# A two-layer kernel: ScalarE sets up Q and K, projections store by halves, rows load by groups of four heads

## The chip, the cores and the metric

The kernel runs on one core of a Trainium2 chip. The metric is the device time of one execution in microseconds (us), here the median of several runs. A core has five engines: TensorE (in profiles PE, its weight loads PEld), VectorE (DVE), ScalarE (ACT), GpSimd (POOL) and SyncE (SP); here SP and GpSimd issue the DMAs. Each engine runs its own list of instructions in order, and they wait for each other by semaphores. "Row n" of a tile is partition n of the on-chip memory.

## The reference, cut to what matters

Two transformer layers over x of 2 x 1024 x 256. Layer 0 is the one the change is about:

```python
h = _layernorm(x) * (1 + ca) + sa                 # ca, sa, ga from silu(c) @ wmod
Q, K, V = proj(Wq, bq), proj(Wk, bk), proj(Wv, bv) # y = h @ W.T + b, 16 heads of 16
Q = Q * cos + _rotate_half(Q) * sin
K = K * cos + _rotate_half(K) * sin
scores = einsum('bhqd,bhkd->bhqk', Q, K) / 4      # causal mask, then softmax
out = einsum('bhqk,bhkd->bqhd', softmax(scores), V)
x = x + ga * (out @ Wo.T + bo)
x = x + gb * ffn(h)                               # layer 0: 8 experts, the best 2 per token
```

Layer 1 has the same outline with another attention (no rotation and no softmax: the squared scores are the weights, normalised by their sum) and another feed-forward part: four blocks of 16 experts of which 8 count, which makes up the second half of the run.

## The kernel before, in words

**Precision.** Products are made exact with split operands: each fp32 matrix is kept as a high part (`fp32r`) and a low part (the difference), and three products are added (`exact`, line 1869). For the scores the parts are stacked along the partitions instead. Tile `Q` (128 partitions x 8 head pairs x 1024 tokens) and the two tiles `K[0]`, `K[1]` (in profiles KA and KB; one for each head of a pair) hold in each half of 64 partitions three blocks of 16 rows, high and low parts of one head, and two rows (`MH`, `ML` = 48, 49) with the negative maximum of each query, which the ones in K's rows add to the scores. The rest of the rows has to be 0 or 1 from the start.

**Start.** SP loads constants, x and the weights. GpSimd fills Q, KA and KB with zeros and ones (five memsets, lines 955 to 957), each behind the one before. VectorE clears small tiles, casts constants, spreads the cosines and sines (`ANGLES`, line 1561), makes the swapping matrix `TURN` (line 1565) and the statistics of x. TensorE makes the modulation (line 1880) once VectorE has reported all of `cvt`, then transposes the angles (line 2102). ScalarE splits the weights (lines 1058 to 1062), copies the table of angles (line 1188), and takes the root for the layer norm (line 1066). SP issues no store of the projections before all fills are done (`rows_init`).

**Projections.** For each of two batches, `rotate_columns` runs on four engines. There are eight parts (`UNIT_PARTS`): two chunks c of eight heads, in each Q and K, in each two halves h of 512 tokens. For one part TensorE multiplies (line 1869), ScalarE adds the bias into the staging tile `STGR` (the raw part, line 1120), TensorE swaps even and odd columns (line 1959), GpSimd multiplies by the cosines (line 913), VectorE by the sines (line 1464) and adds (line 1466), ScalarE rounds to the high part (`high`, line 1111), GpSimd subtracts (`low`, line 906). There is staging space for one chunk: Q and K, all 1024 tokens, both parts. So the raw part of chunk 1 waits until the store of the same matrix of chunk 0 has landed (`stg_out`). ScalarE's order is raw(n), high(n-2); GpSimd's is cosine(n), low(n-1). Then TensorE makes V, which ScalarE copies out (line 1130). Layer 1's `project_columns` has the same staging and the same waits, but its high part is read from the product and its low part made by VectorE, with no copy in between.

**Staging out and in.** SP stores each matrix of a chunk as one DMA of 1024 KB to `qk_mem` (`staged_out`, line 789), and loads it back into the stacked rows (`stacked_rows`, line 752): 12 DMAs for a chunk (two matrices, two heads of each pair, three blocks), each of 16 partitions x 4 head pairs x 1024 tokens, 256 KB. SP's order is: four stores of batch 0, 12 loads of batch 0's chunk 0, four stores of batch 1, 12 loads of batch 0's chunk 1. Batch 1's rows overwrite batch 0's during the attention; GpSimd issues them between its masks, one per step, in stage 2 (chunk 0) and in stage 4 (chunk 1), in layer 0 with two more that clear the maximum rows.

**Attention.** `STEPS` is one written-out order for all engines, of eight stages (`st` with g = 0 to 7): four for batch 0's groups of four heads, four for batch 1's. In a stage TensorE makes scores (line 2058), ScalarE (in layer 1 VectorE too) the exponential (line 1172), GpSimd masks the diagonal (line 946), TensorE multiplies by V (line 2070). In layer 0 each group's maxima come first: TensorE makes the products (line 1913), VectorE reduces them (line 1453), TensorE transposes the result (line 2045), SP copies it through memory into the rows MH and ML (`max_rows`, lines 811 and 815). The first group's maxima stand behind both projections; each later group's are woven into the stage before it and begin 15 steps ahead of that, so in the second half of the stage two before. They wait for the rows of their chunk (`qk_rows`).

## Time and profile before

| | |
|---|---|
| median of 3 runs | 2103.4 us (2102.47 to 2109.7) |
| the profiled execution | 2104.22 us, its span 2102.6 us |
| TensorE busy | 1804.8 us (86%) |
| VectorE, ScalarE, GpSimd busy | 1267.5 us, 612.4 us, 585.2 us |
| granted TensorE clock, mean of the span | 0.939 |
| layer 0: start, up to the root | 0 to 52 us |
| layer 0: projections, up to the first maxima | 61 to 156 us |
| layer 0: first maxima and their way into the rows | 156 to 188 us |
| layer 0: the eight stages of attention | 188 to 481 us |
| layer 1: projections | 994 to 1074 us |

A time line's row has the start, the length from the first start to the last end of what is merged in it, the engine and line, the operation, the tile written and the ones read, and in brackets the idle time before it with what ended it. An engine that is busy for long is not thereby the one that sets the end: the chain of waits, followed back from the last instruction, tells that. The granted clock is given as a share of 2.4 GHz: 1.00 is that, 0.50 is 1.2 GHz.

### The profile page before, as it was taken

Reading aid. Unit: us, or ns where it says so; the run is one execution under the profiler, and the core shown is the slowest. Engines: PE = TensorE matmul, PEld = TensorE weight load, DVE = VectorE, ACT = ScalarE, POOL = GpSimd, SP = SyncE. Lnnn points to the kernel's source line nnn. Section 1 sums busy time; section 2 is a strip of 40 time slices with the busy share of each in tenths; the row PEclk is TensorE's granted clock in tenths of the full one; section 3 lists DMA queues with packets and bytes.
Section 4 is the critical chain, followed back from the end, with each engine's and each line's share of the span. In section 5 each row is a group of like instructions: output and inputs, shape, how many; then the busy total and the mean of one; then the engine's idle time right before and its main releaser. Section 6 shows DMA issues by size and latency. Waiting matters only on the chain.

```text
span 2102.6 us, 30017 instructions
## 1 busy us (share of the span) xinstructions
PE 1804.8 (86%) x9578; PEld 1326.0 (63%) x9578; DVE 1267.5 (60%) x2993; ACT 612.4 (29%) x1072; POOL 585.2 (28%) x850
## 2 busy tenths in 40 slices
PE   2668989997189999980889996999999999999998
PEld 1445545545178998970544544688778878887886
DVE  7438767655623333338445566866676676767668
ACT  1332555564222222324446563200100020011000
...
GB/s 89 79 143 96 78 119 99 53 88 68 128 82 117 101 93 74 35 80 56 154 126 61 61 1 46 30 21 26 14 26 25 20 16 25 30 20 21 20 10 40
DMA packets 68003, 129.94 MB, mean 62 GB/s; under 512 B 8988, under 2 KB 43294, under 8 KB 65824
## 3 DMA queue, kind: packets, MB, share of 16 engines
...
## 4 chain that ended last, share of the span: by engine, by line
PE 72%; DVE 15%; DMA 4%; POOL 3%; issue 3%; ACT 3%; SPq 0%; POOLq 0%; DVEq 0%; ACTq 0%
PE PS L1869 49%; PE PS L2058 7%; PE PS L2070 6%; PE PS L1913 3%; DVE MP L1453 2%; DMA qk_mem<-STGR 2%; POOL slot_mem L989 2%; PE PS L2166 1%; DVE AC L1802 1%; DMA KB<-qk_mem 1%; ACT PR L1172 1%; PE PS L1880 1%; DVE V L1561 1%; DVE PR L1525 1%; PE PS L1917 1%
## 5 line engine op out<-in xcount | busy, mean ns | idle before, releaser
L1802 DVE SCALAR_TENSOR_TENSOR AC<-PS,WP,AC 128x256 f32<-128x256 f32 x896 | 392.9, 479 | 204.7 <-PE PS L1869 199.2
L1869 PE MATMUL PS<-EH,XH 128*128 128x512 f32 x1024 | 410.2, 401 | 0.3
L1869 PE MATMUL PS<-EH,XL 128*128 128x512 f32 x1024 | 404.6, 395 | 0.0
L1869 PE MATMUL PS<-EL,XH 128*128 128x512 f32 x1024 | 404.4, 395 | 0.0
L1172 ACT ACTIVATE PR<-PS 128x1024 f32<-128x1024 f32 (+4 forms) x448 | 274.9, 653 | 234.5 <-PE PS L2058 232.8
L946 POOL TENSOR_SCALAR_AFFINE_SELECT PR<-PR 128x128 f32<-128x128 f32 x512 | 147.8, 293 | 425.3 <-ACT PR L1172 371.0
L1037 POOL TENSOR_TENSOR EL<-ER,EH 128x1024 fp32r<-128x1024 f32 x32 | 77.4, 2418 | 639.2 <-ACT EH L1264 639.2
L1453 DVE TENSOR_REDUCE MP<-PS 128x1 f32<-128x512 f32 (+3 forms) x384 | 194.5, 553 | 86.1 <-PE PS L1913 41.5
L1869 PEld LDWEIGHTS PS<-EH,XH 128*128 128x128 f32 x1024 | 193.0, 188 | 45.8 <-DVE AC L1802 2.5
L1869 PEld LDWEIGHTS PS<-EH,XL 128*128 128x128 f32 x1024 | 193.0, 188 | 45.3
L1869 PEld LDWEIGHTS PS<-EL,XH 128*128 128x128 f32 x1024 | 193.3, 189 | 42.3
L1264 ACT ACTIVATE EH<-ER 128x1024 fp32r<-128x1024 f32 x32 | 34.0, 1061 | 535.5 <-PE PS L1869 535.5
L1869 PE MATMUL PS<-WB,XTH 128*128 x624 | 183.4, 375 | 2.2 <-DVE XTL L1697 1.2
L2070 PE MATMUL PS<-PR,V 128*17 128x512 f32 (+3 forms) x1536 | 156.8, 495 | 3.0 <-POOL PR L946 3.0
L2058 PE MATMUL PS<-Q,KA 128*128 128x512 f32 (+3 forms) x384 | 132.3, 400 | 8.1 <-DVE PR L1526 4.9
L2058 PE MATMUL PS<-Q,KB 128*128 128x512 f32 (+3 forms) x384 | 128.5, 390 | 8.6 <-ACT PR L1172 6.1
L2058 PEld LDWEIGHTS PS<-Q,KA 128*128 128x128 f32 x384 | 64.9, 192 | 106.0 <-ACT PR L1172 55.3
L1869 PEld LDWEIGHTS PS<-WB,XTH 128*128 128x128 f32 x624 | 114.3, 190 | 17.9 <-issue 2.8
L1869 PE MATMUL PS<-WB,XTL 128*128 x312 | 115.3, 369 | 0.0
L1706 DVE TENSOR_TENSOR GG<-PS,SI 128x512 f32<-128x512 f32 x78 | 48.7, 625 | 101.5 <-PE PS L1869 101.5
L1869 PE MATMUL PS<-WB,HH 128*128 x546 | 103.0, 289 | 7.3 <-issue 5.6
L1525 DVE COPY PR<-PS 128x1024 f32<-128x1024 f32 (+3 forms) x64 | 48.5, 757 | 70.6 <-PE PS L2058 70.6
...
## 6 DMA issues: line engine op xcount, KB each, us to landing
...
Q<-qk_mem SPq DMA_DIRECT2D x24, 256.0 KB, 11.4
...
```

What stands on the lines that cost most here:

```text
L946: pool.affine_select(out=diag, in_=diag, compare_op=ALU.is_ge, fill=0.0, base=0, pattern=[[1, P]], channel_multiplier=-1).then_inc(p_mask. ...
L989: pool.indirect_dma_start(slot_mem[:, :], bass.IndirectOffsetOnAxis(ap=IX[:, c, t:t + 1], axis=0), HF[:, t, :], None).then_inc(scattered, 16)
L1037: pool.tensor_tensor(EL[:, par, :, :, :], ER[:, par, :, :, :], EH[:, par, :, :, :].bitcast(F32), ALU.subtract).then_inc(er_lo, 1)
L1172: act.activation(PR[:, k % 2, j, k * P:S], src, ACT.Exp if L == 0 else ACT.Square, scale=1.0 if L else 0.25).then_inc(p_act.sem, 1)
L1453: dve.tensor_reduce(MP[:, j, i, c:c + 1], PS[:, bank[key], 0:w], AX_X, ALU.max).then_inc(max_red.sem, 1)
L1525: link(dve.tensor_copy(dst, src))
L1706: dve.tensor_tensor(GG[:, c0:c0 + w], PS[:, 2 * h + 1, 0:w], SI[:, c0:c0 + w], ALU.mult).then_inc(up_gate, 1)
L1802: dve.scalar_tensor_tensor(out=acc, in0=PS[:, 2 + t % 4, e * D:(e + 1) * D], scalar=weights[:, t, e:e + 1], in1=acc, op0=ALU.mult, op1=ALU ...
L1869: ins = pe.matmul(out_, a, w, start=first and n == 0, stop=last and n == len(pairs) - 1, skip_group_check=True)
L1913: ins = pe.matmul(PS[:, to, 0:w], Q[:, pair, i * P:(i + 1) * P], keys[:, pair, c0:c0 + w], start=True, stop=not last, skip_group_check=True)
L2058: ins = pe.matmul(PS[:, to, lo - 512 * c:512], keys[:, pair, k * P:(k + 1) * P], Q[:, pair, lo:hi], start=True, stop=True)
L2070: ins = pe.matmul(PS[32 * j:32 * j + HD + 1, 4 + c, lo - 512 * c:512], V[:, k, 4 * (g % NQ) + j, :], PR[:, k % 2, j, lo:hi], start=k == 0, ...
```

## The change

ScalarE, not GpSimd, fills Q, KA and KB, in three activations over all 128 partitions, with 0 or with a column of zeros and ones as the bias; VectorE writes that column into two spare columns of `BLK` first. The stores of the projections go by halves of 512 tokens, 512 KB each, with a semaphore for each half, and the raw part of a half waits for its own half alone. In layer 0 the orders of ScalarE and GpSimd close a chunk before the next begins: the high copies and differences of its last two parts no longer stand behind the next chunk's raw parts and cosine products. The rows are loaded by groups of four heads: 12 DMAs of 128 KB for each group, a semaphore for each group, in SP's order loads of group 0 behind batch 0's stores, of group 1 behind the stores of batch 1's chunk 0, of groups 2 and 3 behind those of its chunk 1. GpSimd issues batch 1's rows in stages 1 to 4, a group in each. Halves and groups hold for both layers. The first maxima stay where they were.

```diff
--- before.py
+++ after.py
@@ 
         sum_mm = tally("sum_mm")
         rk_ready = tally("rk_ready")
         v_mm = tally("v_mm")
-        stg_out = {what: tally(f"stg_out_{what}") for what in "qk"}
+        stg_out = {(what, h): tally(f"stg_out_{what}{h}") for what in "qk" for h in range(2)}
         sums_out = tally("sums_out")
         sums_tr = tally("sums_tr")
-        qk_rows = [[tally(f"qk_rows{b}_{n}") for n in range(2)] for b in range(B)]
+        qk_rows = [[tally(f"qk_rows{b}_{g}") for g in range(NQ)] for b in range(B)]
         x_hat = tally("x_hat")
         scaled = tally("scaled")
         h_ready = tally("h_ready")
@@ 
         ht_lo = tally("ht_lo")
         v_ready = tally("v_ready")
         v_moved = tally("v_moved")
+        rows_side = sem("rows_side")
         rows_init = sem("rows_init")
         ones_init = sem("ones_init")
         angles = sem("angles")
@@ 
             if L:
                 for what in (rk_ready, sums_out, sums_tr):
                     what.plan((L, b))
+            for g in range(NQ):
+                qk_rows[b][g].plan((L, b), 16 * (14 if (L, b) == (0, 1) else 12))
             for c in range(2):
-                qk_rows[b][c].plan((L, b), 16 * (14 if (L, b) == (0, 1) else 12))
                 for what in "qk":
-                    stg_out[what].plan((L, b, c), 16)
+                    for h in range(2):
+                        stg_out[what, h].plan((L, b, c), 16)
 
         def max_chunks(i):
 
@@ 
 
         def staging_free(eng, L, b):
             for what in "qk":
-                stg_out[what].wait(eng, (L, B - 1, 1))
+                for h in range(2):
+                    stg_out[what, h].wait(eng, (L, B - 1, 1))
             v_mm.wait(eng, (L, B - 1, TB - 1))
 
-        def stacked_rows(L, b, c):
+        def stacked_rows(L, b, g):
 
             order = [(what, h, n) for what in "qk" for h in range(2) for n in range(3)]
             if (L, b) == (0, 1):
@@ 
                 what, h, r = part
                 if what == "none":
                     row = STK * h + MH
-                    return eng.dma_start(Q[row:row + 2, 4 * c:4 * c + 4, :].bitcast(F32), slot_mem[0:8 * S // D, :].rearrange(
-                        "(p n a) d -> p n (a d)", p=2, n=4)).then_inc(qk_rows[b][c].sem, 16)
-                stg_out[what].wait(eng, (L, b, c))
-                src = qk_mem[b, c, "qk".index(what)].rearrange("(p h d) n s -> h n d p s", p=4, h=2)
-                dst = (Q if what == "q" else K[h])[STK * h + HD * r:STK * h + HD * r + HD, 4 * c:4 * c + 4, :].bitcast(F32)
+                    return eng.dma_start(Q[row:row + 2, 2 * g:2 * g + 2, :].bitcast(F32), slot_mem[0:4 * S // D, :].rearrange(
+                        "(p n a) d -> p n (a d)", p=2, n=2)).then_inc(qk_rows[b][g].sem, 16)
+                for half in range(2):
+                    stg_out[what, half].wait(eng, (L, b, g // 2))
+                src = qk_mem[b, g // 2, "qk".index(what)].rearrange("(g p h d) n s -> g h n d p s", g=2, p=2, h=2)
+                dst = (Q if what == "q" else K[h])[STK * h + HD * r:STK * h + HD * r + HD, 2 * g:2 * g + 2, :].bitcast(F32)
                 n = r // 2 if what == "q" else r % 2
-                return eng.dma_start(dst, src[h, n]).then_inc(qk_rows[b][c].sem, 16)
+                return eng.dma_start(dst, src[g % 2, h, n]).then_inc(qk_rows[b][g].sem, 16)
             return [(lambda eng, part=part: load(eng, part)) for part in order]
 
         def scores_of(key, k):
@@ 
 
             attention_loads(0)
 
-            def staged_out(L, b, c, what):
-                stg_lo.wait(sp, (L, b, c, what, 1))
-                sp.dma_start(qk_mem[b, c, "qk".index(what)],
-                             STGR[:, "qk".index(what), :, :].bitcast(F32)).then_inc(stg_out[what].sem, 16)
+            def staged_out(L, b, c):
+                for what in "qk":
+                    for h in range(2):
+                        cols = slice(512 * h, 512 * h + 512)
+                        stg_lo.wait(sp, (L, b, c, what, h))
+                        sp.dma_start(qk_mem[b, c, "qk".index(what), :, :, cols],
+                                     STGR[:, "qk".index(what), :, cols].bitcast(F32)).then_inc(stg_out[what, h].sem, 16)
 
             def staged_batches(L):
-                for b in range(B):
-                    for c in range(2):
-                        staged_out(L, b, c, "q")
-                        staged_out(L, b, c, "k")
-                    for load in stacked_rows(L, 0, b):
+
+                staged_out(L, 0, 0)
+                staged_out(L, 0, 1)
+                for g in range(NQ):
+                    for load in stacked_rows(L, 0, g):
                         load(sp)
+                    if g < 2:
+                        staged_out(L, 1, g)
 
             sp.wait_ge(zero_t, 1)
             zrows = slot_mem.rearrange("(c p r) d -> c p (r d)", p=P, r=2)
             sp.dma_start(zrows[0], no_slots).then_inc(zero_first, 16)
-            sp.wait_ge(rows_init, 5)
+            sp.wait_ge(rows_init, 3)
             staged_batches(0)
             for st in STEPS[0]:
                 if st[0] != "ms":
@@ 
                     raw = STG[what][1][:, cols].bitcast(F32)
                     rot_mm.wait(pool, (0, b, c, what, h))
                     pool.tensor_tensor(raw, raw, TABLE[:, 0, cols], ALU.mult).then_inc(turned.sem, 1)
-                    if n:
+                    if n % 4:
                         low(n - 1)
-                low(len(UNIT_PARTS) - 1)
+                    if n % 4 == 3:
+                        low(n)
 
             def mask(L, b):
 
-                loads = {2: stacked_rows(L, 1, 0), 4: stacked_rows(L, 1, 1)}
+                loads = {g + 1: stacked_rows(L, 1, g) for g in range(NQ)}
                 for st in STEPS[L]:
                     if st[0] == "move":
                         t = st[1]
@@ 
                     tile = X[:, b * TB + t, :]
                     pool.tensor_tensor(tile, tile, GT2[:, t % 2, :], ALU.add).then_inc(x_new.sem, 1)
 
-            for n, (rows, value) in enumerate(((K[0][0:STK], 1.0), (K[0][STK:P], 0.0), (Q, 0.0), (K[1][0:STK], 0.0), (K[1][STK:P], 1.0))):
-                pool.memset(rows[:, :, :].bitcast(F32), value).then_inc(rows_init, 1)
-                pool.wait_ge(rows_init, n + 1)
             pool.wait_ge(angle_tr, 2)
             pool.memset(V[:, :, :, HD:HD + 1], 1.0).then_inc(ones_init, 1)
             pool.wait_ge(table, 2)
@@ 
                     qk_mm.wait(act, u)
                     if c or b:
 
-                        stg_out[what].wait(act, (0, b, 0) if c else (0, b - 1, 1))
+                        stg_out[what, h].wait(act, (0, b, 0) if c else (0, b - 1, 1))
                     kind = 2 * "qk".index(what) + c
                     act.activation(STG[what][1][:, 512 * h:512 * h + 512].bitcast(F32), PS[:, n % 2, :], ACT.Identity,
                                    bias=BQ[:, kind:kind + 1]).then_inc(raw_ready.sem, 1)
-                    if n >= 2:
+                    if n % 4 >= 2:
                         high(n - 2)
-                high(6)
-                high(7)
+                    if n % 4 == 3:
+                        high(n - 1)
+                        high(n)
                 if b == 0:
                     act.wait_ge(ones_init, 1)
                 for t in range(TB):
@@ 
                     qk_mm.wait(act, u)
                     if c or b:
 
-                        stg_out[what].wait(act, (L, b, 0) if c else (L, b - 1, 1))
+                        stg_out[what, h].wait(act, (L, b, 0) if c else (L, b - 1, 1))
                     src = PS[:, n % 4, :]
                     act.activation(STG[what][0][:, 512 * h:512 * h + 512], src, ACT.Identity,
                                    bias=BC[:, 0:1]).then_inc(stg_hi.sem, 1)
@@ 
                 for t in range(TB):
                     output_high(L, B - 1, t)
 
+            act.wait_ge(rows_side, 4)
+            act.wait_ge(zero_t, 1)
+            for n, rows in enumerate((Q, K[0], K[1])):
+                act.activation(rows[:, :, :], no_slots[:, None, 0:1].to_broadcast([P, HN // 2, S]), ACT.Identity,
+                               bias=(BLK[:, 4 + n:5 + n] if n else 0.0)).then_inc(rows_init, 1)
             act.wait_ge(cvt, 5)
             high_weights(0)
             act.wait_ge(angle_tr, 2)
@@ 
 
             dve.sem_inc(ev_b, T)
             dve.memset(no_slots, 0.0).then_inc(zero_t, 1)
+            for h in range(2):
+                dve.memset(BLK[STK * h:STK * h + STK, 5 + h:6 + h], 1.0).then_inc(rows_side, 1)
+                dve.memset(BLK[STK * h:STK * h + STK, 6 - h:7 - h], 0.0).then_inc(rows_side, 1)
             dve.memset(PS[:, 4:6, :], 0.0).then_inc(psum_zero, 1)
             dve.memset(BZ[:, :].bitcast(F32), 0.0).then_inc(cvt, 1)
             dve.memset(BOZ[:, :].bitcast(F32), 0.0).then_inc(cvt, 1)
@@ 
 
                 _, g, i, j = st
                 pair, keys = 2 * (g % NQ) + j // 2, K[j % 2]
-                if (i, j) == (0, 0) and g % 2 == 0:
-                    qk_rows[g // NQ][g % NQ // 2].wait(pe, (L, g // NQ))
+                if (i, j) == (0, 0):
+                    qk_rows[g // NQ][g % NQ].wait(pe, (L, g // NQ))
                 for c, (c0, w) in enumerate(max_chunks(i)):
                     free((L, b) + st + (c,))
                     to = bank[(L, b) + st + (c,)]
@@ 
             def attend(L, b):
                 for st in STEPS[L]:
                     key = (L, b) + st
-                    if L == 1 and st[0] == "st" and st[2:] == (0, 0) and st[1] % 2 == 0:
-                        qk_rows[st[1] // NQ][st[1] % NQ // 2].wait(pe, (L, st[1] // NQ))
+                    if L == 1 and st[0] == "st" and st[2:] == (0, 0):
+                        qk_rows[st[1] // NQ][st[1] % NQ].wait(pe, (L, st[1] // NQ))
                     if st[0] == "ont":
                         t = st[1]
                         on_ready.wait(pe, (L, b, "otr", NQ - 1, t // 4))
```

## Rows read from the trace of the kernel before

**Rows 1.** The page, the chain that ended last, by engine.

```profile
PE 72%; DVE 15%; DMA 4%; POOL 3%; issue 3%; ACT 3%; SPq 0%; POOLq 0%; DVEq 0%; ACTq 0%
```

**Rows 2.** Time line of GpSimd, first 61 us: the last two of five fills.

```profile
22.14 14.76 POOL L956 MEMSET KB<- 64x8192 f32 x2
```

**Rows 3.** Time line of VectorE, the same stretch: a cast and two small copies.

```profile
7.93 7.02 DVE L1313 CAST BE<-CST 128x128 fp32r<-128x128 f32 x1
...
29.96 7.03 DVE L1565 COPY MOD<-CST 128x64 f32<-128x64 f32 x2
```

**Rows 4.** Time line of TensorE, the same stretch: transposes of the angles.

```profile
46.55 1.91 PE L2102 MATMUL PS<-CST,V 128*128 128x128 f32 x16
```

**Rows 5.** Time line of ScalarE, the same stretch: silu, weights, tables, root.

```profile
4.79 0.21 ACT L1052 ACTIVATE CS<-CS 128x8 f32<-128x8 f32 x1 [2.57 <-DMA CS<-in_cT]
17.59 1.48 ACT L1058 ACTIVATE WH<-PR 128x1536 fp32r<-128x1536 f32 x1 [12.60 <-DMA BLK<-in_bqkv]
...
20.24 0.40 ACT L1062 ACTIVATE BOZ<-PR 2x256 fp32r<-2x256 f32 x1
48.50 1.94 ACT L1188 ACTIVATE ON<-PS 128x1024 f32<-128x1024 f32 x2 [27.86 <-PE PS L2102]
...
51.75 0.22 ACT L1066 ACTIVATE SM<-SM 128x16 f32<-128x16 f32 x1
```

**Rows 6.** Time line of ScalarE, 61 to 190 us: raw part 4.

```profile
83.03 0.69 ACT L1120 ACTIVATE STGR<-PS,BLK 128x512 f32<-128x512 f32 x1 [6.30 <-DMA qk_mem<-STGR]
```

**Rows 7.** Chain of waits, to 260 us: two Q stores, copy of the maxima.

```profile
79.08 3.86 DMA qk_mem<-STGR
...
123.31 11.50 DMA qk_mem<-STGR
...
181.03 4.04 DMA max_rows<-MT
```

**Rows 8.** Stages 1, 2: length; busy PE, PEld, DVE, ACT, POOL; clock; DMA, GB/s.

```profile
224.20:259.90 35.70, 35.52 (x237) 19.30 (x233) 26.34 (x58) 21.31 (x34) 9.35 (x32) 1.00 0.14 50
259.90:304.70 44.80, 37.84 (x237) 20.48 (x233) 26.62 (x58) 21.53 (x34) 16.04 (x46) 0.92 0.78 137
```

**Rows 9.** Time line of all engines, 948.5 to 950.5 us: a fill and VectorE.

```profile
949.03 1.04 ACT L1252 ACTIVATE KB<-OT 128x1024 fp32r<-128x1024 f32 x1
949.03 0.49 DVE L1742 SCALAR_TENSOR_TENSOR GT<-Q,W,ON 128x256 f32<-128x256 f32 x1
```

**Rows 10.** Time line of GpSimd, 61 to 190 us: cosine 5, difference 7.

```profile
90.11 1.29 POOL L913 TENSOR_TENSOR STGR<-STGR,ON 128x512 f32<-128x512 f32 x1 [1.68 <-PE PS L1959]
...
100.22 1.29 POOL L906 TENSOR_TENSOR STGR<-STGR 128x512 fp32r<-128x512 f32 x1 [0.31 <-ACT STGR L1111]
```

**Rows 11.** DMA, 161 to 185 us: busy tenths in 40 slices, and packets.

```profile
DMA  9999999998999999999989999999999899995200
...
DMA packets 886, 2.65 MB, mean 111 GB/s; under 512 B 186, under 2 KB 250, under 8 KB 884
```

**Rows 12.** DMA issues, 187 to 700 us: count, KB each, median us to landing.

```profile
max_rows<-MT SPq DMA_DIRECT2D x7, 32.0 KB, 1.8
```

**Rows 13.** Waits, TensorE, 187 to 700 us: total us, times, longest.

```profile
PE PS L1913 <- DMA KB<-qk_mem: 9.6, 2, 6.9
```

**Rows 14.** Time line of ScalarE, layer 1: raw parts 0 and 7, both batches.

```profile
1000.75 0.67 ACT L1142 ACTIVATE STGR<-PS,BC 128x512 fp32r<-128x512 f32 x1
...
1017.62 0.69 ACT L1142 ACTIVATE STGR<-PS,BC 128x512 fp32r<-128x512 f32 x1 [1.30 <-PE PS L1869]
...
1037.80 0.67 ACT L1142 ACTIVATE STGR<-PS,BC 128x512 fp32r<-128x512 f32 x1
...
1059.11 0.69 ACT L1142 ACTIVATE STGR<-PS,BC 128x512 fp32r<-128x512 f32 x1 [1.73 <-PE PS L1869]
```

**Rows 15.** Busy time by stretch, columns as in Rows 8: clock after two pauses.

```profile
83.50:84.00 0.50, 0.23 (x1) 0.24 (x2) 0.00 (x0) 0.50 (x2) 0.00 (x0) 0.50 0.00 0
93.40:94.40 1.00, 1.00 (x3) 0.20 (x3) 0.11 (x1) 1.00 (x3) 0.73 (x1) 1.00 0.00 0
```

## The prediction

> **What bounds the kernel now.** I read four views. First the page: the chain that ended last is 72% TensorE, so an edit elsewhere pays only where that chain leaves TensorE [rows 1]. The diff touches three such places: the start, the two projections of layer 0, and the row loads that feed maxima and scores. So next I read the time line of each engine over the first 61 us. GpSimd runs five fills back to back until 36.9 us [rows 2]. VectorE shows a 128x128 cast of 7.0 us and two copies of 64 elements of 7.0 us, which end as a fill ends (14.9 and 37.0 us) [rows 3]: their length is a wait for GpSimd. Only then can TensorE make the modulation and transpose the angles, until 48.5 us [rows 4], and ScalarE the tables (to 50.4 us) and the root (to 52.0 us) [rows 5]. Third, ScalarE's time line in the projections: raw part 4 waits 6.3 us for a store of Q [rows 6]; the chain of waits shows that store at 3.9 us in batch 0 and at 11.5 us in batch 1 [rows 7], where 3 MB of row loads are ahead of it in the queue. Last, the stages of layer 0's attention: the stage that fetches rows of batch 1 takes 44.8 us, the one before it 35.7 us [rows 8].
>
> All sums are made against the profiled execution, 2104.2 us (span 2102.6 us and 1.6 us around it), which stands 0.8 us above the median of the three runs, 2103.4 us.
>
> **Part 1, the fills, step by step.** Removed: five GpSimd memsets. With them gone VectorE's casts and copies need only their own time, and the modulation has its inputs once its weights are in, at about 9 us; it and the transposes take 11.4 us (37.0 to 48.5 us [rows 3, 4]), so the angles are there at about 20.5 us. Added: three ScalarE fills of 8192 elements. The trace shows no such fill; the nearest rows are 1024 elements in 1.04 us [rows 9] and 1536 in 1.48 us [rows 5], 0.86 ns an element, so 1.48 + 6656 x 0.00086 = 7.2 us, or 7.1 us back to back. They begin after the silu at 5.0 us [rows 5] and end at 26.3 us. The high parts of the weights, queued behind them on ScalarE, take 17.6 to 20.6 us now [rows 5], 3.05 us, and end at 29.3 us; the tables add 1.94 us, table load and root 1.53 us: 32.8 us instead of 52.0 us. ScalarE is then the late one; VectorE's statistics (some 7 us after x has landed at 14 us) and TensorE's 20.5 us are hidden below it. Four tiny memsets on VectorE lie in its idle time. From the root on the order is unchanged. **Gain 19.2 us.** Bounds: 1.3 us less if a table load comes before the fills; 1.3 us more if a fill goes at 0.8 ns an element.
>
> Could a ScalarE fill hold VectorE as a GpSimd fill does? A 1024-element fill at 949.03 us runs beside a VectorE operation that starts in the same moment and takes 0.49 us [rows 9]: no. Were it otherwise, VectorE would finish with the third fill and the start would end some 7 us later, 2059 us. The Trainium skill (SBUF — State Buffer, section SBUF: two separate sides) says that VectorE and GpSimd alone share a pair of ports, and that ScalarE never waits on anyone there; the trace agrees with both halves.
>
> **Part 2, projections of layer 0.** (Times of the old run.) Now raw part 4 stands ahead of ScalarE's copies 2 and 3, and GpSimd's part 4 ahead of its difference 3, so the stores of K wait for the one of Q to land; and a whole store must land before either half is overwritten. The change ends a chunk completely first and waits by halves. Batch 0: GpSimd's difference 1 ends at 79.0 us, where the store is issued [rows 7]; part 3 follows (1.29 us [rows 10]), then VectorE's sum and ScalarE's copy (0.7 us each, as the 0.69 us of [rows 6]) to 81.7 us. Raw part 4 starts there, not at 83.0 us: its half store was issued at 76.5 us, and no row shows a half store, but it is not longer than the whole one's 3.9 us, and lands by 80.4 us. The second store wait (7.1 us before raw part 6) goes too, as K's halves land by 87 us. Then TensorE and GpSimd set the pace. From raw part 4 to GpSimd's part 5 it is 7.1 us now, at the low clock (83.03 to 90.11 us [rows 6, 10]), so 88.8 us; six GpSimd operations at 1.25 us (parts 5 to 7, differences 4 to 6) give 96.3 us, and difference 7 ends at 97.8 us instead of 101.5 us [rows 10]. **Gain 3.7 us.** Batch 1 repeats it, **3.7 us**, and its long store goes: 1.57 MB of rows are ahead of it, which at the queue's 111 GB/s [rows 11] take 14 us; issued from 98 us they are through at 112 us, 5 us before batch 1's first half store (117 us). **Gain 11.5 - 3.9 = 7.6 us.** I price a halved row load by its bytes, because the engines are busy to nine tenths and over in nearly all slices while nothing but row loads is queued [rows 11].
>
> No row here shows a row load of 128 KB. The Trainium skill (DMA: Bandwidth & Descriptors, section Measured) speaks against halving: batch to 1 MiB or more. By its fit (same page, section Anatomy of one DMA: 2.0 us and the bytes) 128 KB would be 2.3 us, an estimate; one after another that would be as long as the whole loads, which is the slower rival below.
>
> Behind batch 1's last store SP queues 24 row loads (3.1 MB, 28 us, to about 168 us); the copy of the maxima, now at 181.03 us [rows 7], comes at 166 us. It takes 4.0 us now, alone 1.8 us [rows 7, 12]. **Gain 1.0 us** of 0 to 2.2. The first maxima stay behind both projections and cost what they cost.
>
> **Part 3, row loads in the attention.** GpSimd now issues batch 1's rows in stages 2 and 4, the maxima ask for them half a stage later, and TensorE stands 6.9 and 2.7 us (9.6 us in two waits) [rows 13]. With a quarter in each of the stages 1 to 4 each group's rows come a stage before they are asked for. Stage 2 falls from 44.8 to the 35.7 us of its neighbours [rows 8], **9.1 us** (the wait, and the low clock after it: 0.92 over the stage against 1.00); stage 4 gains the wait, **2.7 us** (at most 4). The 28 added issues on GpSimd stand between masks that the products wait for. Their price is 0.48 us each (16.0 less 9.4 us of GpSimd for 14 more instructions [rows 8]); they are covered by GpSimd's idle time, since stage 2 with 14 of them has no TensorE idle time but the wait (44.8 - 37.8 = 7.0 us). Bounds 0 and 28 x 0.48 = 13 us if each made a mask late.
>
> **Part 4, layer 1.** Its fills and copies don't change. In batch 1 ScalarE waits for the Q store behind the rows; with half the rows ahead that wait is gone. In batch 0, without it, raw part 7 comes 16.87 us after raw part 0 (1000.75 to 1017.62), in batch 1 21.31 us (1037.80 to 1059.11) [rows 14]: **4.4 us**. Batch 1's last stores now queue behind the second group's rows and land at about 1068.7 us; ScalarE's first square wants them at 1070. Between nothing and 2 us is lost there; I take nothing.
>
> **Sum.** 19.2 + 3.7 + 3.7 + 7.6 + 1.0 + 9.1 + 2.7 + 4.4 = 51.4 us. 2104.2 - 51.4 = 2052.8 us, against the median 2052.0 us.
>
> **The rivals.**
> - *The clock stays high.* In batch 0 TensorE pauses 4.1 us before part 4's swap and goes on at 0.50, 1.2 GHz [rows 15]; now it would pause 2.7 us. A pause of 1.7 us (to 93.1 us) left it at 1.00, 2.4 GHz [rows 15]. So both can happen; I take the low level. At the high one GpSimd's part 5 starts at 85.7 us and the batch ends 3 us earlier: twice 2.9 us, **2046 us**.
> - *The rows are still waited for* in stages 2 and 4: 11.8 us less, **2064 us**. Against it: 14 loads take some 18 us and have a stage.
> - *Fills dearer*, or VectorE held by them: **2059 us**.
> - *The 7 us on VectorE are its own*, not a wait, and the change doesn't do what it says: no gain at the start, **2071 us**. Against it: the ends match those of the fills.
> - *The slower one: a row load costs by the DMA, not by the byte.* 12 loads of 256 KB take about 26.7 us, 2.2 us each; were a half 2.2 us too, batch 1's first store would wait again (5 us), 24 loads would hold the copy of the maxima until 214 us (43 us), and in layer 1 the last stores would land 15 us after ScalarE wants them and raw part 4 come 2 us late: 65 us lost, **2117 us**. It begins at 1.04 us a load, where 24 of them outlast the 25 us of the first maxima, and turns the sign at about 2.0 us. Against it: the engines are full now, so the time is bytes.
>
> **How the numbers follow.** Forecast 0.52 (own range 2047 to 2058), clock high 0.22, rows still late 0.08, fills dearer 0.06, VectorE slow on its own 0.04, by the DMA 0.05, mixtures 0.03. The range 2042 to 2066 us holds the first four and leaves out 2071, 2117 and the mixtures. A measurement of this kernel tells 0.5% (10.5 us) from no change. Faster 0.93, within 0.5% 0.03, slower 0.04.
>
> **What would show it.** Right: the root's end near 33 us and no VectorE cast over 1 us; the last V copy of batch 1 near 122 us, first scores near 152 us; no TensorE wait on rows of K in layer 0 and stage 2 within 0.5 us of stage 1; batch 1 of layer 1 as long as batch 0. Wrong: row loads of 128 KB landing 2 us apart, fills over 7.5 us, or a maxima copy that lands over 4 us after its issue.

## The result and the profile after

The changed kernel takes 2045.13 us (median of 4 runs, 2043.75 to 2047.24) against 2104.86 us before (median of 4, 2102.47 to 2109.7): a ratio of 0.9714, 95% interval 0.9693 to 0.9735. The profiled execution took 2043.75 us with a span of 2042.1 us; against the 2104.2 us of the profiled one before, that is 60.5 us less, where the sum said 51.4.

I went through the same views. On the page of the changed kernel, the busy times, the chain by engine and by line, and the DMA issues (count, KB each, median us to landing):

```profile
span 2042.1 us, 30347 instructions
...
PE 1791.2 (88%) x9578; PEld 1320.9 (65%) x9578; DVE 1237.9 (61%) x2997; ACT 633.1 (31%) x1075; POOL 577.5 (28%) x897
...
PE 74%; DVE 14%; ACT 4%; POOL 3%; issue 3%; DMA 1%; SPq 0%; POOLq 0%; DVEq 0%; ACTq 0%
...
qk_mem<-STGR SPq DMA_DIRECT2D x32, 512.0 KB, 3.7
```

DMA has gone from 4% to 1% of the chain [rows 1]; ScalarE is busy for 20.7 us longer, which is the fills (21.1 us by the rows below). The time lines of the start, first of VectorE, then of ScalarE:

```profile
5.05 0.22 DVE L1330 CAST BE<-CST 128x128 fp32r<-128x128 f32 x1
...
6.73 0.30 DVE L1582 COPY MOD<-CST 128x64 f32<-128x64 f32 x2
```

```profile
4.89 7.01 ACT L1196 ACTIVATE Q<-MR 128x8192 fp32r<-128x8192 f32 x1
11.81 7.11 ACT L1196 ACTIVATE KA<-MR,BLK 128x8192 fp32r<-128x8192 f32 x1
18.82 7.10 ACT L1196 ACTIVATE KB<-MR,BLK 128x8192 fp32r<-128x8192 f32 x1
25.83 1.47 ACT L1066 ACTIVATE WH<-PR 128x1536 fp32r<-128x1536 f32 x1
...
31.98 0.22 ACT L1074 ACTIVATE SM<-SM 128x16 f32<-128x16 f32 x1
```

The cast of 7.02 us and the pair of copies of 7.03 us [rows 3] last 0.22 and 0.30 us, the fills 7.0 to 7.1 us each (estimated 7.1 to 7.2), and the root ends at 32.2 us (sum: 32.8). Then the stages (columns as in Rows 8): stages 0, 1, 2, 4 and 6 of layer 0's attention.

```profile
145.00:180.60 35.60, 35.50 (x224) 19.24 (x223) 26.35 (x57) 20.80 (x33) 9.35 (x32) 0.97 0.22 80
180.60:216.30 35.70, 35.52 (x238) 19.31 (x234) 26.38 (x58) 21.28 (x34) 16.71 (x46) 1.00 0.29 97
216.30:252.00 35.70, 35.51 (x237) 19.34 (x233) 26.31 (x58) 21.28 (x34) 16.52 (x46) 1.00 0.37 123
287.80:329.60 41.80, 41.43 (x294) 25.48 (x290) 30.73 (x69) 23.52 (x41) 20.63 (x53) 1.00 0.34 111
368.20:404.00 35.80, 33.77 (x212) 17.25 (x208) 21.68 (x46) 20.70 (x34) 8.90 (x31) 0.95 0.16 58
```

Stage 2 is 35.7 us long instead of 44.8. Stage 1 now holds 14 of GpSimd's issues, whose busy time has gone from 9.35 us [rows 8] to 16.71 us, and is as long as it was. In TensorE's waits from 130 to 500 us no row of DMA is left. By stretch of the run, in both profiled executions:

| gain, us | sum | measured |
|---|---|---|
| start, to the first transposes (61.05 to 41.58) | 19.2 | 19.5 |
| projections of batch 0 (43.4 to 36.6, from there to the last V copy) | 3.7 | 6.8 |
| projections of batch 1 (51.9 to 37.4) | 11.3 | 14.4 |
| last V copy to the first scores (31.3 to 29.3) | 1.0 | 2.0 |
| stages 2 and 4 (44.8 to 35.7, 46.0 to 41.8) | 11.8 | 13.3 |
| stages 0 and 6 (36.5 to 35.6, 34.3 to 35.8) | 0 | 0.9 - 1.5 |
| rest of layer 0, up to the root of layer 1 (507.1 to 504.0) | 0 | 3.1 |
| layer 1: root to first transposes (5.5 to 7.8) | 0 | -2.3 |
| layer 1: from there to the first scores (79.9 to 77.3) | 4.4 | 2.6 |
| layer 1: stage 4 (33.2 to 31.6) | 0 | 1.6 |

Two rows of the table belong together. Just before and just behind the root of layer 1, VectorE has two operations on 16 elements that GpSimd's clearing of Q can hold (the last experiment explains it). In the kernel before, the first of them lasted 5.42 us and the second 0.17 us; now they last 1.97 and 2.49 us. So the gain of 3.1 us in the rest of layer 0 is this wait (5.42 - 1.97 = 3.4 us), and so is the loss of 2.3 us behind the root; together the two waits are 1.1 us shorter, and the remainder of the rest of layer 0 is as long as it was. The first of the two, in the kernel before:

```profile
982.58 5.42 DVE L1390 TENSOR_SCALAR SM<-MV 128x16 f32<-128x16 f32 x1
```

### The profile page after: what moved, and what is told of

It is laid out like the page before. It is cut to its first block, busy times and chain, and to the rows that moved or that the text cites. A ratio compares the mean times of both kernels' runs of the same rounds, so it can differ in the third digit from the quotient of the medians.

```text
span 2042.1 us, 30347 instructions
## 1 busy us (share of the span) xinstructions
PE 1791.2 (88%) x9578; PEld 1320.9 (65%) x9578; DVE 1237.9 (61%) x2997; ACT 633.1 (31%) x1075; POOL 577.5 (28%) x897
## 4 chain that ended last, share of the span: by engine, by line
PE 74%; DVE 14%; ACT 4%; POOL 3%; issue 3%; DMA 1%; SPq 0%; POOLq 0%; DVEq 0%; ACTq 0%
PE PS L1886 51%; PE PS L2075 7%; PE PS L2087 6%; PE PS L1930 3%; DVE MP L1470 2%; POOL slot_mem L997 2%; PE PS L2183 1%; DVE AC L1819 1%; ACT PR L1181 1%; POOL STGR L923 1%; PE PS L2002 1%; PE PS L1934 1%; PE PS L2097 1%; DVE PR L1542 1%; PE PS L1912 1%
## 5 line engine op out<-in xcount | busy, mean ns | idle before, releaser
L1470 DVE TENSOR_REDUCE MP<-PS 128x1 f32<-128x512 f32 (+3 forms) x384 | 194.3, 552 | 71.1 <-PE PS L1930 41.8
L1886 PEld LDWEIGHTS PS<-WB,HH 128*128 128x128 f32 x546 | 86.0, 193 | 9.5 <-issue 9.4
```

The source lines that it names most:

```text
L1470: dve.tensor_reduce(MP[:, j, i, c:c + 1], PS[:, bank[key], 0:w], AX_X, ALU.max).then_inc(max_red.sem, 1)
L1886: ins = pe.matmul(out_, a, w, start=first and n == 0, stop=last and n == len(pairs) - 1, skip_group_check=True)
```

## The experiments

Each was run 5 times (e1 4 times), in four groups: e1 to e4, e5 to e8, e9 to e11, and e12. The kernel before ran 9 times in each group, with medians of 2103.6, 2107.0, 2107.3 and 2104.3 us, so across groups ratios are better compared than times. The changed kernel was run again in the third (e10). "By the ratios" below means the difference of two ratios, times 2105 us.

### The fills

**e1**, the kernel before with the change's fills and nothing else of it:

```diff
-            for n, (rows, value) in enumerate(((K[0][0:STK], 1.0), ...
-                pool.memset(rows[:, :, :].bitcast(F32), value).then_inc(rows_init, 1)
-                pool.wait_ge(rows_init, n + 1)
...
+            for n, rows in enumerate((Q, K[0], K[1])):
+                act.activation(rows[:, :, :], no_slots[:, None, 0:1].to_broadcast([P, HN // 2, S]), ACT.Identity,
+                               bias=(BLK[:, 4 + n:5 + n] if n else 0.0)).then_inc(rows_init, 1)
```

> The kernel before, with only the fills moved to ScalarE. If VectorE's long copies were waits for GpSimd's fills, the root ends at 32.2 us instead of 52.0 us and all that follows comes 19.5 us earlier: 2084 us. If the 7 us were VectorE's own, the root stays near 52 us and the time at 2103 us. If the fills gained more than the start (by another phase of the granted clock), up to 3 us on either side of 2084 us.

2082.38 us (2080.78 to 2084.53), ratio 0.9900 (0.9885 to 0.9915): 21.2 us less. Root end 32.3 us, first transposes 41.7 us: the fills bring what they bring without the rest of the change. The start is a term by itself.

**e8** puts the five fills back on GpSimd, but behind VectorE's small copies:

```diff
-            for n, rows in enumerate((Q, K[0], K[1])):
-                act.activation(rows[:, :, :], ...
+            pool.wait_ge(cvt, 8)
+            for n, (rows, value) in enumerate(((K[0][0:STK], 1.0), ...
+                pool.memset(rows[:, :, :].bitcast(F32), value).then_inc(rows_init, 1)
+                pool.wait_ge(rows_init, n + 1)
```

> The changed kernel with all five fills on GpSimd as before, but started when VectorE has made its casts and copies (7 us), so they run until about 43 us. The root then ends at 24 us. If VectorE is held by a running GpSimd fill in every operation that reads and writes on-chip memory alone with one input, then the third step of the root's refinement waits to 28 us and the two lower bounds on the gate (line 1362) wait to 35 and 43 us, and the first transposes come at 43 us instead of 41.6 us: 2046 to 2047 us. If the wait only concerned the large copies, the first transposes come at 34 us: 2037 us.

2051.15 us (2046.41 to 2052.69), ratio 0.9728 (0.9709 to 0.9748), some 3 us more than the changed kernel by the ratios, whose intervals overlap; in the stretch it is clear. The root ends at 28.3 us, not at 24, and the first transposes come at 44.7 us. The time lines of e8, GpSimd and then VectorE:

```profile
7.12 13.89 POOL L968 MEMSET KA<- 64x8192 f32 x2 [6.47 <-DVE MOD L1581]
21.07 6.93 POOL L968 MEMSET Q<- 128x8192 f32 x1
28.06 13.89 POOL L968 MEMSET KB<- 64x8192 f32 x2
```

```profile
21.75 6.28 DVE L1406 TENSOR_SCALAR SM<-MV 128x16 f32<-128x16 f32 x1
...
28.81 0.17 DVE L1396 TENSOR_TENSOR SM<-SM 128x16 f32<-128x16 f32 x1
29.02 5.99 DVE L1397 TENSOR_SCALAR SM<-SM 128x16 f32<-128x16 f32 x1
35.04 0.17 DVE L1398 TENSOR_TENSOR SM<-SM 128x16 f32<-128x16 f32 x1
```

Two operations on 16 elements last 6 us, and each ends as a fill ends: 21.75 + 6.28 = 28.03 us beside 21.07 + 6.93 = 28.00 us, and 35.01 us in the middle of the pair of KB's fills. So a GpSimd fill holds a VectorE operation of this form however small it is. The operations with two tensors as inputs take 0.17 us in the same stretch. The Trainium skill (SBUF — State Buffer, section Who interferes with whom) names copy, cast and tensor-scalar as the forms that can take the ports shared with GpSimd, and says of an operation with two tensors that it meets only GpSimd's reads, which a fill has none of; both rows agree. The expectation had named this form of operation, and foresaw that the second of these two would be held; it overlooked the tensor-scalar operation ahead of the root, the first of the two, which is why the root was expected at 24 us.

**e7** spreads the fills over both engines: GpSimd clears Q behind the copies, ScalarE fills KA and half of KB before the weights and the other half behind the root (`fill(n, a, b)` sets the head pairs a to b of `K[n]`).

```diff
-            for n, rows in enumerate((Q, K[0], K[1])):
-                act.activation(rows[:, :, :], ...
+            fill(0, 0, 8)
+            fill(1, 0, 4)
...
                     root(("A", L))
+                    if L == 0:
+                        fill(1, 4, 8)
...
+            pool.wait_ge(cvt, 8)
+            pool.memset(Q[:, :, :].bitcast(F32), 0.0).then_inc(rows_init, 1)
             pool.wait_ge(angle_tr, 2)
```

> The changed kernel with the fills spread: GpSimd clears Q once VectorE has made its casts and copies (about 7 us), ScalarE fills KA and half of KB while it waits for the weights, and the other half of KB after the root. The high parts of the weights then start when the weights land (17.6 us), and the root ends at about 24.2 us instead of 32.2 us. If ScalarE's fills are what ends last at the start, all comes 8 us earlier: 2037 us. If something else is late there (VectorE's statistics, TensorE's angles at 20.1 us), less is gained: 2041 us or more.

2039.45 us (2035.21 to 2040.91), ratio 0.9679 (0.9662 to 0.9696). The root ends at 23.5 us, 8.7 us before that of the changed kernel. **e11** is the same kernel beside the changed one, **e10**, in one job:

> The changed kernel itself, beside the next one on the same chip: 2045 us.

> The kernel with the fills spread, once more beside the changed one. Its root ended at 23.5 us instead of 32.2 us. If the start is passed on whole, 8 to 9 us below the changed kernel: 2036 to 2037 us. Its batches of projections took 0.9 us and 1.6 us more in the first look, by low clock behind part 5; if that is its rule and not chance, 6 us below: 2039 us.

e10 2046.91 us (2043.68 to 2049.47), ratio 0.9714 (0.9698 to 0.9730); e11 2039.33 us (2036.68 to 2040.86), ratio 0.9677 (0.9660 to 0.9693). So spread fills are worth another 7.6 us: ScalarE had been the late engine of the start. The time line of ScalarE in e11, the root and the last portion of the fills behind it:

```profile
23.27 0.21 ACT L1076 ACTIVATE SM<-SM 128x16 f32<-128x16 f32 x1
23.39 3.69 ACT L1201 ACTIVATE KB<-MR,BLK 128x4096 fp32r<-128x4096 f32 x1
```

### Order and halves in the projections of layer 0

**e2** is the changed kernel with the old order of ScalarE and GpSimd, halves kept:

```diff
-                    if n % 4:
-                        low(n - 1)
-                    if n % 4 == 3:
-                        low(n)
+                    if n:
+                        low(n - 1)
+                low(len(UNIT_PARTS) - 1)
...
-                    if n % 4 >= 2:
+                    if n >= 2:
                         high(n - 2)
-                    if n % 4 == 3:
-                        high(n - 1)
-                        high(n)
+                high(6)
+                high(7)
```

> The changed kernel with the engines' order of before in layer 0's projections (ScalarE: raw n, high n-2; GpSimd: cosine n, difference n-1, across the chunks), stores and waits still by halves. If the order pays as my sum said (raw part 4 behind both stores' work), each batch loses 3 to 4 us: 2052 us. The rival is that the waits by halves pay alone: by the lengths of the rows raw part 4 starts 2 us earlier than now, K's half stores go out 1 to 2 us later, and the chunk ends within 1 us of now: 2044 to 2046 us.

2046.38 us (2042.44 to 2047.38), ratio 0.9726 (0.9713 to 0.9739). Batch 0 takes 36.6 us from its transposes to the last V copy, as in the changed kernel; batch 1 takes 39.0 us instead of 37.4, with a clock of 0.50 from 81.0 to 87.5 and from 108.0 to 111.5 us. **e3** keeps the new order and stores whole matrices, with one wait for each:

```diff
-                    for h in range(2):
-                        cols = slice(512 * h, 512 * h + 512)
-                        stg_lo.wait(sp, (L, b, c, what, h))
-                        sp.dma_start(qk_mem[b, c, "qk".index(what), :, :, cols], ...
+                    stg_lo.wait(sp, (L, b, c, what, 1))
+                    sp.dma_start(qk_mem[b, c, "qk".index(what)], ...
```

> The changed kernel with whole stores of 1024 KB and one wait for both halves; the new order stays. Raw part 4 waits till the whole Q store lands, 1.3 us later than now, and TensorE's pause grows from 2.6 to about 3.9 us. If the clock then falls to 1.2 GHz as it did before the change, each batch of layer 0 loses 4.4 us: 2054 us. If it stays at 2.4 GHz, each loses 1.3 us: 2048 us. Layer 1 loses nothing in either.

2051.08 us (2047.39 to 2054.89), ratio 0.9755 (0.9741 to 0.9768). Batch 0 takes 40.7 us, batch 1 41.2 us. e1, with neither, took 43.8 us in batch 0. So the order alone is worth 3.1 us there (43.8 - 40.7), halves alone 7.2 us (43.8 - 36.6), and both together 7.1: with halves, the order adds nothing in that batch. These differences hold what the clock adds: e1 and e3 pause for 4.0 us before part 4's swap and go on at 0.50, e2 pauses for 0.8 us and stays at 1.00. What is left is GpSimd's pace. The chain of waits of the changed kernel between parts 2 and 4:

```profile
54.35 1.30 POOL STGR L923
55.65 1.24 POOL STGR L916
56.89 1.24 POOL STGR L923
58.13 1.25 POOL STGR L916
59.38 1.25 POOL STGR L923
60.72 0.70 DVE STGR L1483
61.98 0.68 ACT STGR L1128
62.70 1.13 PE PS L1976 x2
```

GpSimd goes from operation to operation with no gap. No DMA stands in the chain any more, where a store of 3.86 us stood before [rows 7].

### The clock after the pause

Before part 4's swap TensorE pauses in every version. In the changed kernel, by the time line of TensorE, and by busy time of the stretch behind the pause (columns as in Rows 8):

```profile
62.70 1.13 PE L1976 MATMUL PS<-STGR,MOD 128*128 128x512 f32 x2 [2.59 <-ACT STGR L1128]
```

```profile
62.50:63.50 1.00, 0.80 (x3) 0.49 (x3) 0.00 (x0) 0.73 (x2) 0.92 (x1) 1.00 0.47 174
```

The pause is 2.59 us (forecast 2.7), and the clock stays at 1.00, 2.4 GHz, where before it was 0.50 after 4.1 us [rows 15]. Batch 1, and both batches of e10, show the same after 2.56 to 2.60 us. **e6** lengthens the pause by two unused ScalarE operations before raw part 4, in both batches; **e9** is e6 with 14 unused matmuls in the pause, so that the delay is the same and TensorE is idle for 1.15 us only.

```diff
+                    if n == 4:
+                        act.activation(OT[:, :], X[:, 0:4, :].rearrange("p t d -> p (t d)"), ACT.Copy)...
+                        act.wait_ge(pause, 2 * b + 1)
+                        act.activation(OT[:, 0:512], X[:, 0:2, :].rearrange("p t d -> p (t d)"), ACT.Copy)...
+                        act.wait_ge(pause, 2 * b + 2)
                     act.activation(STG[what][1]...
...
+                    if n == 4:
+                        for _ in range(14):
+                            pe.matmul(PS[:, 7, :], WH[:, 0, 0:P], HTT[0][:, 0, 0:512], start=True, stop=True)
```

> The changed kernel with 1.8 us of idle copies (1024 and 512 elements into a tile nobody reads) on ScalarE ahead of raw part 4 in both batches of layer 0, so that TensorE pauses 4.4 us there instead of 2.6 us. If the clock falls to 1.2 GHz after such a pause, as before the change after 4.1 us, the two batches lose 3.6 us and 2.9 us more each: 2054 us, and the stretch behind the pause shows 0.50. If the clock stays, only the delay is lost: 2049 us at most.

> The kernel with raw part 4 of layer 0 delayed by 1.8 us in both batches (which took 2053.0 us, its last V copy of batch 1 ending at 125.0 us), and now 14 matmuls without use (3.2 us, into an accumulator bank that is free) on TensorE in that pause, so that it stands still for some 1.3 us only. If what was lost beyond the delay is the clock, the stretch behind shows 1.00, the last V copy of batch 1 ends at 119.3 us (115.7 us of the changed kernel and twice 1.8), and the time is 2048 to 2049 us. If the loss comes from the delay's way through ScalarE and GpSimd, the copy stays at 125 us and the time at 2053 us.

e6: 2053.00 us (2052.67 to 2056.39), ratio 0.9746 (0.9730 to 0.9761), with batch 1's last V copy at 125.0 us, 9.35 us after that of the changed kernel, for a delay of 2 x 1.8 us. e9: 2052.72 us (2050.22 to 2053.93), ratio 0.9737 (0.9720 to 0.9753), with that copy at 119.9 us. Of e6, TensorE behind the pause, the stretch in which it goes on, and ScalarE's raw part 6:

```profile
65.04 2.07 PE L1982 MATMUL PS<-STGR,MOD 128*128 128x512 f32 x2 [4.36 <-ACT STGR L1134]
```

```profile
64.50:68.00 3.50, 2.96 (x5) 1.74 (x6) 0.70 (x1) 1.06 (x2) 0.81 (x1) 0.50 0.54 203
```

```profile
69.71 0.69 ACT L1134 ACTIVATE STGR<-PS,BLK 128x512 f32<-128x512 f32 x1 [4.15 <-PE PS L1892]
```

The same three of e9:

```profile
65.23 1.13 PE L1985 MATMUL PS<-STGR,MOD 128*128 128x512 f32 x2 [1.15 <-ACT STGR L1134]
```

```profile
64.50:68.00 3.50, 2.77 (x10) 1.81 (x11) 0.86 (x2) 1.49 (x3) 1.30 (x1) 1.00 0.61 228
```

```profile
67.76 0.69 ACT L1134 ACTIVATE STGR<-PS,BLK 128x512 f32<-128x512 f32 x1 [2.01 <-PE PS L1892]
```

With the same delay the clock is 0.50 in e6 and 1.00 in e9, the two swaps take 2.07 us and 1.13 us, and raw part 6 comes 2 us apart; to the end of batch 1 e9 is 5.1 us ahead, some 2.6 us a batch (the rival of the forecast had 2.9). What the low clock costs here is thereby shown in the stretch. It is not shown in the whole time: the medians of e6 and e9 differ by 0.3 us (1.9 us by the ratios, within the intervals). In e9's profiled execution the rest of layer 0 took 509.7 us, 5.7 us more than the changed kernel's, in a part that the edit doesn't touch; see the last section on that noise. e3 falls to 0.50 as well, at 62.8 and at 103.8 us, so that part of what whole stores cost is the clock.

The pause of 2.6 us is another matter: it does not settle the level. e4 (batch 0), e5, e7, e8, e11 and e12 have the same pause of 2.56 to 2.61 us before the same swap, and of these 11 pauses 10 are followed by some 4 us at 0.50, among them batch 0 of e4 and e5, in which nothing differs yet from the changed kernel. The clearest pair is batch 1 of e7 and of e11, one and the same kernel. The swap behind the pause and the stretch from 1.06 us later, e7 and then e11:

```profile
93.44 1.13 PE L1983 MATMUL PS<-STGR,MOD 128*128 128x512 f32 x2 [2.60 <-ACT STGR L1132]
...
94.50:98.00 3.50, 3.50 (x10) 2.40 (x8) 1.39 (x2) 1.00 (x2) 1.28 (x1) 0.52 0.88 277
```

```profile
93.04 1.12 PE L1983 MATMUL PS<-STGR,MOD 128*128 128x512 f32 x2 [2.60 <-ACT STGR L1132]
...
94.10:97.60 3.50, 3.50 (x15) 2.54 (x14) 2.09 (x3) 1.32 (x2) 2.41 (x2) 1.00 0.93 284
```

So two traced executions can differ by the clock alone. e7's batches took 38.1 and 39.6 us (1.5 and 2.2 us more than the changed kernel's, where the expectation of e11 says 0.9 and 1.6), e11's 38.3 and 37.4 us. e11's median came at the second of its two forecasts, 2039 us. The changed kernel was traced twice, in the fastest of its 4 and of its 5 runs; whether its slower ones lost the clock isn't known. What the low level costs after a pause of 2.6 us can be read in batch 0: 38.1 to 38.6 us in e4, e7, e8 and e11 instead of 36.6, and from raw part 4 to GpSimd's part 5 5.7 to 5.8 us instead of 4.2.

### The row loads

**e4** is the changed kernel with the rows by eight heads, 256 KB a load, in the stages and the SP order of before:

```diff
-                for g in range(NQ):
-                    for load in stacked_rows(L, 0, g):
-                        load(sp)
-                    if g < 2:
-                        staged_out(L, 1, g)
+                for b in range(B):
+                    for c in range(2):
+                        staged_out(L, b, c)
+                    for load in stacked_rows(L, 0, b):
+                        load(sp)
...
-                loads = {g + 1: stacked_rows(L, 1, g) for g in range(NQ)}
+                loads = {2: stacked_rows(L, 1, 0), 4: stacked_rows(L, 1, 1)}
```

> The changed kernel with the rows loaded by eight heads (256 KB a DMA), in the old order of SP and in stages 2 and 4 of GpSimd. By my steps: the Q store of batch 1 waits behind 3 MB of rows again (7.6 us), the copy of the maxima takes 4 us instead of 1.8 us (2 us), stage 2 takes 44.8 us again (9.1 us), stage 4 loses 2.7 to 4.2 us, batch 1 of layer 1 loses 4.4 us: 26 to 27 us, 2072 us. The rival: with half stores the queue lets the first half through in time and the first and last of these are not lost: 2060 us.

2068.72 us (2062.84 to 2069.12), ratio 0.9828 (0.9814 to 0.9841), so the rows by groups of four, with their size, their place in SP's order and their stages, are worth 24 us by the ratios. Its profiled run ends layer 0's attention 25.7 us later than the changed kernel's: 2.2 us from batch 0, 10.5 us from batch 1's projections, 1.8 us from the maxima and stage 0, 8.4 us from stage 2, 2.9 us from stage 4. The 2.2 us of batch 0 are no work of the rows, since no row load is issued before that batch's last store: the clock fell there after the pause, as above. Where it waits, in the time line of ScalarE (raw part 4 of batch 1) and in the waits of TensorE from 130 to 500 us (total, times, longest):

```profile
109.68 0.69 ACT L1125 ACTIVATE STGR<-PS,BLK 128x512 f32<-128x512 f32 x1 [8.02 <-DMA qk_mem<-STGR]
```

```profile
PE PS L1927 <- DMA KB<-qk_mem: 8.1, 2, 5.4
```

Layer 1 has something else to say: raw part 4 of batch 1 does wait for a store in e4 (5.1 us), yet raw part 7 comes 16.95 us after raw part 0, as in the changed kernel (16.87), not 21.3 us [rows 14]. In e3, with whole stores and the finer rows, it comes 16.84 us after. So each of the two, halves or finer rows, brings the 4.4 us of layer 1 by itself; the forecast had put them down to the rows alone.

**e5** cuts each row load once more, to 64 KB, at the same bytes:

```diff
-                return eng.dma_start(dst, src[g % 2, h, n]).then_inc(qk_rows[b][g].sem, 16)
+                for pair in range(2):
+                    ins = eng.dma_start(dst[:, pair:pair + 1, :], src[g % 2, h, n, :, pair:pair + 1, :]).then_inc(qk_rows[b][g].sem, 16)
+                return ins
```

> The changed kernel with each row load of 128 KB cut in two of 64 KB: the same bytes, twice the DMAs. If a row load costs by its bytes, nothing changes: 2045 us, within 2 us. If it costs by the DMA, the 48 loads behind batch 1's last stores take 56 us instead of 28 us, the copy of the maxima lands 28 us late, and batch 1's first store waits again: 2075 us or more.

2057.68 us (2053.55 to 2058.76), ratio 0.9760 (0.9742 to 0.9778): 10 us more by the ratios, neither nothing nor the tens of microseconds of a price by the DMA. The profiled execution is 15.0 us longer, mainly in three places. The projections of layer 0 end 6.1 us later, with the clock at 0.50 from 47.8, 64.8, 85.3 and 105.8 us. That can't be put down to the size of the loads: 3.9 us of it fall in batch 0, before the first row load is issued (79.8 us), and the two batches, 40.5 and 39.6 us, are as long as those of e12 with 128 KB loads (40.6 and 39.6). The maxima's copy lands 3.6 us after its issue instead of 1.8. And the stages 1 to 3 of layer 1 take 25.3, 25.3 and 25.9 us instead of 23.8, 23.8 and 23.9, while those of layer 0 are unchanged. There GpSimd's 24 issues of 0.49 us stand between the masks. The products with V over layer 1's attention, first the changed kernel, then e5 (busy us, mean ns, idle time before them and what ended it):

```profile
L2087 PE MATMUL PS<-PR,V 128*17 128x512 f32 (+3 forms) x768 | 74.4, 490 | 2.6 <-POOL PR L957 2.6
```

```profile
L2089 PE MATMUL PS<-PR,V 128*17 128x512 f32 (+3 forms) x768 | 74.4, 490 | 7.5 <-POOL PR L959 7.5
```

TensorE waits 4.9 us more for masks. That GpSimd's issues are covered holds for 12 in a stage of layer 1, and no longer for 24.

What a row load costs, by packets on DMA in a stretch with no store in the queue, in the changed kernel from 124 to 140 us and in e5 from 128 to 140 us (its last store lands at 127.0 us):

```profile
DMA packets 947, 2.57 MB, mean 161 GB/s; under 512 B 321, under 2 KB 321, under 8 KB 946
```

```profile
DMA packets 787, 1.62 MB, mean 135 GB/s; under 512 B 394, under 2 KB 394, under 8 KB 786
```

Before it was 111 GB/s [rows 11]. e4, with 256 KB loads, moves 121 GB/s from 140 to 152 us. Neither of the two prices of the forecast (by the byte at 111 GB/s, by the DMA at 2.2 us) is right: loads half as large moved their bytes a third faster or more. At 64 KB the DMA engines are busy for 0.54 of the stretch only, where the changed kernel has them full: SP issues 48 loads in 25.5 us (121.9 to 147.4 us), one in 0.53 us, and issues the maxima's copy right behind the last. For most of that stretch the issuing sets the pace, not the DMA.

### A last one, from a line of the changed kernel

The changed kernel loses 2.3 us between root and first transposes of layer 1, and gained 3.4 us just before. Its time line there, GpSimd and then VectorE:

```profile
926.01 6.99 POOL L1033 MEMSET Q<- 128x4096 f32 x2 [6.79 <-DVE GT L1759]
```

```profile
927.58 1.97 DVE L1407 TENSOR_SCALAR SM<-MV 128x16 f32<-128x16 f32 x1
...
930.53 2.49 DVE L1398 TENSOR_SCALAR SM<-SM 128x16 f32<-128x16 f32 x1
```

It is e8's picture again: the first operation ends with the first of the two clearings (3.5 us each), the second with the second. In the kernel before and in e8 the first operation was held through both, 5.42 us, and the second not at all, so "in all kernels so far" in the expectation is not right; why it got in between the two clearings in the others is open. **e12** is e7 with that clearing put behind VectorE's gate of the modulation:

```diff
             pool.wait_ge(g_used, T)
+            mod_ready.wait(pool, (2, 1))
             for c in range(2):
                 pool.memset(Q[:, 4 * c:4 * c + 4, :].bitcast(F32), 0.0).then_inc(q_zero, 1)
```

> The changed kernel with the fills spread (GpSimd clears Q behind VectorE's copies, ScalarE fills KA and KB in two portions), and one more edit at the start of layer 1: GpSimd's two clearings of Q there (7.0 us together) wait until VectorE has finished the modulation's gate, instead of starting beside VectorE's statistics. In all kernels so far two VectorE operations on 128x16 elements there, of a form that takes 0.17 us elsewhere, last 1.97 and 2.49 us, each until one of the two clearings ends. Theory one, VectorE's tensor-scalar operations wait for a running GpSimd clearing: both take 0.17 us, the time from the second-to-last statistics to the first transposes of layer 1 falls by 1.8 + 2.3 = 4.1 us, from root end to first transposes 7.77 us becomes 5.45 us, and the median falls by some 4 us from the 2039.4 us of the two runs with spread fills, to about 2035 us. Theory two, these operations are long for another reason (the square root before them, the low clock): the two stay at 2.0 and 2.5 us and the median within 1 us of 2039.4, or above it if the later clearing delays a store of layer 1. Known noise: the part of layer 0 behind the attention takes 500 to 510 us in different executions, so the trace's stretch decides and not the median.

The same two operations of e12:

```profile
927.09 0.17 DVE L1415 TENSOR_SCALAR SM<-MV 128x16 f32<-128x16 f32 x1
...
928.25 0.17 DVE L1406 TENSOR_SCALAR SM<-SM 128x16 f32<-128x16 f32 x1
```

0.17 us each, and 5.46 us from root to transposes (expected 5.45). Theory one holds, 4.1 us in the stretch. The median, 2037.86 us (2036.02 to 2041.46), ratio 0.9680 (0.9662 to 0.9699), can't be told from e7's and e11's; whether the 4 us reach the end stays open. In the profiled execution the projections of layer 0, which the edit doesn't touch, took 4.6 us longer than e11's, by stretches at 0.50.

## Why the prediction was right, and where its steps were wrong

The time was forecast at 2052.0 us, within 2042 to 2066, and came at 2045.1. In order of the steps:

- **What bounds the kernel, and part 1.** Right in mechanism and size: 19.5 us for 19.2, by e1 without the rest of the change. The fill was estimated from two rows at 7.1 us and lasted 7.0 to 7.1 us. That a ScalarE fill doesn't hold VectorE is shown by the casts of 0.22 us beside it. The step also said that ScalarE becomes the late engine; e7 is what follows from it, and I had not drawn the conclusion.
- **Part 2, order and halves.** The times of the start of raw part 4 and of the pause were right (2.59 us for 2.7). The term that failed is "7.1 us now, at the low clock", from raw part 4 to GpSimd's part 5: it took the low level, with no reason given, and its length from a row behind a pause of 4.1 us. In the changed kernel's two traced executions the clock stays at 1.00 in both batches and the interval is 4.2 us, so each batch brings 3.1 us more than 3.7 (6.8, and 14.4 instead of 11.3). That is the rival *the clock stays high*, which had 0.22 against 0.52. It was no rule that the forecast missed: after the same pause e4, e5, e7, e8, e11 and e12 show 0.50 in 10 of 11 cases, so "both can happen" was the right reading, and which one the traced executions showed is in part luck. But even at the low level the interval is 5.7 to 5.8 us there, so the term was too long by 1.3 us in either case. The rival's price of 2.9 us a batch is what the low clock costs after the longer pause (e6 and e9: 2.6); after the pause of 2.6 us it is 1.5 to 2.0 us. Its total of 2046 us is within 1 us of the median, partly because terms outside it cancel (see the end of this section). The credit within the part was wrong as well: the text led with the new order, but by e2 and e3 halves alone carry the gain, and the order matters only without them.
- **The long store of batch 1**, 7.6 us: gone, in the changed kernel and in e3. In e4, where the rows ahead of it are whole, it stays (a wait of 8.0 us). Right.
- **Maxima's copy**, 1.0 us of 0 to 2.2: 2.0 us. It lands 1.8 us after its issue, as when alone, because the 24 row loads behind the stores were through at about 142 us, at 161 GB/s and not at 111.
- **Part 3.** Stage 2 fell by 9.1 us, the term to the tenth; stage 4 by 4.2 us instead of 2.7, since I counted the wait and not the low clock behind it (0.96 over the stage before, 1.00 now), which in stage 2 I had counted. Stage 0 gained 0.9 us with a higher clock (0.94 to 0.97) and stage 6 lost 1.5 us (1.00 to 0.95), a fall that no step had; its cause stays open. The 28 issues cost nothing, as said; e5 shows where that ends.
- **Part 4, layer 1.** Batch 1 came at 16.87 us, exactly the figure taken from batch 0. The mechanism named (fewer rows ahead of the store) is enough by e3, but not needed: by e4 half stores do it too. The net gain is 2.6 us: batch 0 now begins at a low clock, 0.50 over its first 7 us where it was 0.71. Columns as in Rows 8, the changed kernel, then before:

```profile
937.60:944.60 7.00, 5.50 (x21) 4.74 (x22) 4.89 (x7) 4.49 (x8) 0.00 (x0) 0.50 0.00 0
```

```profile
993.70:1000.70 7.00, 5.31 (x22) 4.31 (x22) 4.85 (x7) 4.45 (x8) 0.00 (x0) 0.71 0.01 2
```

- **The slower rival**, row loads priced by the DMA: refuted at 128 KB, where its sign was that loads land 2 us apart; at 161 GB/s one takes 0.8 us. (Its price of 2.2 us for a load of 256 KB doesn't match the forecast's own 111 GB/s, which makes 2.4 us.) The figure that the prediction quoted from the Trainium skill (DMA: Bandwidth & Descriptors, section Measured), to batch to 1 MiB or more, is given there for loads to 128 partitions, and these write 16. It would have kept the 256 KB loads; e4, which has them, is 24 us slower, but it changes their place in the queue and their stages too. No run has loads of 256 KB in the new places, so how much of the 24 us is size isn't shown. Cut again to 64 KB the kernel is 10 us slower: some 5 us of that are GpSimd's issues in layer 1, 2.4 us the way of the maxima to the first exponential, and the clock in the projections, which is not theirs, is in it as well.

Of the 9 us that the sum missed, the projections are 6, the rest of layer 0 3.1, stages 0 and 4 and layer 1's stage 4 4, the copy 1; against it stand 2.3 us at the start of layer 1, 1.8 us behind it and 1.5 us in stage 6. Only the first of these was a rival of the forecast. The others, some 8 us one way and 5.6 us the other, cancel in part, and that they do is luck.
